# Local attention on one core: the squares of the last unit and the exponential of the first group change places on ScalarE

**Trace summary.** The page is one execution under the profiler, slowest core; times in us unless marked ns, Lnnn a source line. Parts: engine busy times, 40 slices in busy tenths (PEclk is TensorE's granted clock), DMA queues, the critical chain, the costliest instruction groups (busy, mean ns, idle before and its releaser), DMA issues. The chain is left out here.

```text
span 2338.7 us, 79410 instructions
## 1 busy us (share of the span) xinstructions
PE 2112.5 (90%) x28692; PEld 1618.0 (69%) x28692; DVE 1606.6 (69%) x3862; ACT 1197.7 (51%) x2449; POOL 943.1 (40%) x1551
## 2 busy tenths in 40 slices
PE   5988888888876999999999979959999999999799
PEld 3555555555544777777777769847777777777698
DVE  3677777777744777777777757647777777777576
ACT  1566666666643444444444448624444444444486
POOL 1455555555533333333333305533333333333055
PEclk7899999999966999999999989969999999999899
DMA  4000000000001111111111101111111111111011
GB/s 144 2 1 0 0 0 0 0 0 0 0 1 29 30 28 27 27 27 27 27 27 27 25 22 34 38 30 29 28 27 27 27 27 27 27 27 25 22 34 38
DMA packets 68463, 54.96 MB, mean 24 GB/s; under 512 B 7520, under 2 KB 66320, under 8 KB 68240
## 3 DMA queue, kind: packets, MB, share of 16 engines
q1 hardware_dynamic: 68368, 53.69, 9.3%
HBM read 11.73 MB, written 8.39 MB: 9 GB/s over the span
## 5 line engine op out<-in xcount | busy, mean ns | idle before, releaser
L822 POOL TENSOR_TENSOR b_unit_all<-b_rot_c,b_rot_s 128x256 f32<-128x256 f32 x512 | 387.9, 778 | 812.6 <-DVE b_rot_s L1092 510.7
L573 DVE TENSOR_REDUCE a_row_max<-quad 128x2 f32<-128x256 f32 (+1 forms) x512 | 261.3, 552 | 106.7 <-PE quad L429 103.5
L1091 DVE TENSOR_TENSOR b_rot_c<-bank,b_tab_c 128x512 f32<-128x512 f32 x256 | 176.6, 690 | 220.8 <-ACT b_sq_all L1204 214.0
L295 POOL TENSOR_SCALAR_AFFINE_SELECT a_probs<-a_probs 128x256 f32<-128x256 f32 x512 | 196.7, 408 | 266.9 <-ACT a_probs L702 265.4
L702 ACT ACTIVATE a_probs<-quad 128x768 f32<-128x768 f32 x256 | 207.7, 811 | 173.9 <-PE quad L441 152.4
L1204 ACT ACTIVATE b_sq_all<-bank 128x512 f32<-128x512 f32 x256 | 152.5, 596 | 266.7 <-PE bank L874 266.7
L1055 DVE TENSOR_REDUCE b_row_max<-quad 128x4 f32<-128x512 f32 (+1 forms) x256 | 198.9, 819 | 107.2 <-PE quad L923 107.2
L1185 ACT ACTIVATE b_probs<-quad 128x1280 f32<-128x1280 f32 x128 | 158.7, 1240 | 177.8 <-PE quad L953 177.8
L872 PE MATMUL bank<-b_hT_hi,b_w_qk_hi 128*128 128x256 f32 x512 | 175.2, 342 | 38.1 <-DVE b_rot_s L1092 25.4
L1092 DVE TENSOR_TENSOR b_rot_s<-bank,b_tab_s 128x512 f32<-128x512 f32 x256 | 174.3, 681 | 0.0
L1108 DVE TENSOR_TENSOR b_heads<-b_unit_all,b_rep 128x512 f32<-128x512 f32 x256 | 164.3, 683 | 0.0
(11 more groups left out here) (181 smaller groups left out, 5698.0 us busy)
## 6 DMA issues: line engine op xcount, KB each, us to landing
b_rep<-b_rn SPq DMA_DIRECT2D x256, 128.0 KB, 2.6
out<-c_res SPq DMA_DIRECT2D x64, 128.0 KB, 1.8
xa<-L_attn_x_dram SPq DMA_DIRECT2D x32, 128.0 KB, 2.2
b_sq_all<-b_w_qk_dram SPq DMA_DIRECT2D x3, 512.0 KB, 3.3
a_sel_raw<-a_sel_dram SPq DMA_DIRECT2D x1, 1024.0 KB, 8.0
b_sq_all<-b_w_v_dram SPq DMA_DIRECT2D x3, 256.0 KB, 3.5
b_w_o<-b_w_o_dram SPq DMA_DIRECT2D x3, 256.0 KB, 3.7
c_w<-c_w_dram SPq DMA_DIRECT2D x2, 342.0 KB, 3.1
```

The source lines that it names most:

```text
L295: nc.gpsimd.affine_select(out=diag, in_=diag, pattern=[[0, 2], [1, 128]], compare_op=ALU.is_ge, fill=0.0, base=0, channel_multiplier=-1).t ...
L573: nc.vector.tensor_reduce(row_maxs[par][:, i, h:h + 2], pair_s[:, :, cols], AX.X, ALU.max).then_inc(max_set, 1)
L822: nc.gpsimd.tensor_tensor(g["unit"][u][:, half, :], g["rot_c"][u % 2][:, half, :], g["rot_s"][u % 2][:, 1 - half, :], ALU.add).then_inc(s_ ...
L1091: nc.vector.tensor_tensor(g["rot_c"][u % 2][:], src, g["tab_c"][:, u % 2], ALU.mult).then_inc(s_["rot"], 1)
```

**Old kernel.**

| | us |
|---|---|
| time, median of 3 | 2334.59 |
| lowest, highest | 2332.44, 2339.84 |
| profiled execution, its own time | 2340.28 |
| profiled execution, span | 2338.7 |
| TensorE busy in the span | 2112.5 (90%) |
| VectorE busy | 1606.6 (69%) |
| ScalarE busy | 1197.7 (51%) |
| GpSimd busy | 943.1 (40%) |

**Reference program.**

```python
q, k, v = split(shift_token(x) @ wqkv)
q = l2norm(q) * qs                    # t / max(norm(t), 1e-12)
k = l2norm(k) * ksc
q, k = rotary_xpos(q, k)
# windows of 64 tokens; each looks at itself and the one before
sim = einsum('bhwid,bhwjd->bhwij', bq * 8.0, bk)
attn = softmax(where(mask, -big, sim))
x = x + merge_heads(einsum('bhwij,bhwjd->bhwid', attn, bv)) @ wo
```

**Change tried.** On ScalarE, in each period of the window stage, the squares of unit 3 of sequence `p + 1` are issued ahead of the exponential of group 0 of sequence `p - 1`, and no longer behind it. No other engine's order changes.

```diff
@@ in ScalarE's period of window_stage
                     set_hT(p + 2)
                 if live(p):
                     set_v(p, 0, par)
+                if live(p + 1):
+                    square(p + 1, 3)
                 if live(p - 1):
                     exp_group(p - 1, 0)
-                if live(p + 1):
-                    square(p + 1, 3)
                 if live(p):
                     set_v(p, 1, par)
                 if live(p + 2):
```

**Outcome.** New time over old: 0.9916, so faster.

| | kernel before | changed kernel |
|---|---|---|
| time, median of 4 | 2336.88 us | 2318.35 us |
| lowest, highest | 2332.44, 2339.84 us | 2317.02, 2319.54 us |
| ratio to the kernel before | | 0.9916 (95% interval 0.9903 to 0.9929) |
| profiled execution, its own time | 2340.28 us | 2318.14 us |
| profiled execution, span | 2338.7 us | 2316.5 us |

The account below looks back on a forecast made before the run. The prediction took TensorE to bound the kernel in local attention; 64 sequence passes times 0.23 us, 15 us, came off 2334.6 us to give 2319.6 us. It predicted 2320 us, with a range of 2308 to 2335.

Parts of the forecast that it names:

- the wait of the scores: TensorE's next scores, wanting the banks at 1020.0, wait for the exponential's end at about 1020.05 and start at about 1020.2.
- What sets the pace: Local attention: TensorE sets the pace, busy for 195.18 us of 200 us at a granted clock of 1.00.
- The main cause: TensorE's head sums wait for ScalarE's last squares; starting at about 1019.0 instead of 1019.43, worth 0.4 us a sequence.
- What is given back: Next scores on TensorE: nearly half of the gain is lost to a new wait, about 0.23 us a sequence left.
- The sum: Window stages: 64 sequence passes (32, two layers) times 0.23 us is 15 us; 2334.6 - 15 = 2319.6.
- The rest of ScalarE: Value copies and next input's high part slip about 1 us; logarithm moves from 1021.09 to about 1021.2, off TensorE's path.
- The other side: Exponential ends 0.5 us later than counted, scores start 0.25 us past their old start: 16 us more, 2350 us; slower 0.12.

**Why the prediction was right.**

The prediction was 2320 us; the kernel took 2318.35 us, 0.9916 of the kernel before. The mechanism held, and one term, the wait of the scores, was about twice its measured size. That the absolute time is met within 2 us is in part luck: the forecast gain was 15 us and the measured one 18.5 us, but it was taken off 2334.6 us, while the median of the kernel before was 2336.9 us.

- **What sets the pace.** It said that TensorE does, in the window stage. Right: with VectorE's rotation of the last unit delayed again to where it was before the change, and a little more, the kernel took 2320.4 us (0.9927 of the kernel before) and kept its gain, although the logarithm of the norms then also came later than before the change; with TensorE's head sums delayed in the same manner and VectorE left alone it took 2345.8 us (1.0039).
- **The main cause.** It said that the head sums would start 0.4 us earlier in each sequence pass, because the squares they need no longer stand behind an exponential of 1.24 us on ScalarE. Right, and this is the cause of the measured gain: the head sums started 1.05 us behind the last matmul of the projection instead of 1.46 us, 0.41 us earlier, and when they were put back by 0.56 us the kernel lost 10 us against the kernel before, 64 times the 0.15 us by which they then came later than there. The prediction read this wait as 32.0 us over 64 passes, 0.5 us each; the starts give 0.41 us each, 26 us.
- **What is given back.** It said that the next scores would wait for the later exponential, and that nearly half of the gain would go there, 0.23 us being left. The mechanism was right: with the exponential moved one place further back, the scores started 1.84 and 1.74 us behind the head sums instead of 1.05 and 1.14 us and the kernel took 2361.9 us; with half of the exponential put into ScalarE's idle time ahead of the squares, they started 1.00 us behind and it took 2312.5 us. The term that was mis-sized is this wait: it cost 0.05 and 0.14 us in periods of the two kinds in turn, about 0.1 us and not 0.2 us. The start of the head sums had been taken as about 1.03 us behind the last matmul of the projection, and measured was 1.05 us; the start of the scores as about 2.23 us behind it, and measured were 2.10 and 2.19 us. The hand-over from the end of the exponential to the scores, taken as 0.12 us from the one that the trace showed between the squares and the head sums (0.13 us by its rows), was 0.05 us in one kind of period and 0.15 us in the other, and the end of the exponential lay 0.03 us earlier than counted.
- **The sum.** 64 times 0.23 us was 15 us; the starts give a mean of 0.31 us, 20 us, and the two window stages became 9.6 and 9.9 us shorter, 19.5 us together. The medians differ by 18.5 us. With half of the exponential ahead of the squares the two stages became another 6.1 us shorter, which is the price of the wait.
- **The rest of ScalarE.** It said that copying the values and the high part of the next input would slip by about 1 us. The high part slipped by 0.7 us (2.41 us behind the last matmul of the projection instead of 1.70), and TensorE did not wait for it. It said that the logarithm of the norms would start 0.1 us later; it started 0.4 us earlier (2.72 us behind, before 3.12), since before it had waited 0.99 us for VectorE, and VectorE was now ahead. Neither set TensorE's pace.
- **The other side.** The prediction's way to a slower kernel was that the exponential would end 0.5 us later than counted, and the scores pass their old start. That did not happen. The kernel with one copy of 0.6 us more ahead of the exponential shows what it costs: the scores passed their old start by 0.43 and 0.33 us, and it took 26 us more than the kernel before.

**What to carry to other kernels.**

Where two results of one engine are wanted by the pacing engine, order them by when it wants them, not by when their inputs come: the exponential's input was ready 0.7 us before that of the squares, but its result was wanted 1 us later. Before such a swap, add up the new end of the piece that is moved back and compare it with the start of its consumer in the same timeline, for here 0.6 us more would have turned the gain into a loss. If the swap leaves the engine idle ahead of the urgent piece, as much of the other piece as fits into the gap can be cut off and put there.

**What the runs showed of the hardware.**

- A wait's name and its price differ. Before the scores the trace named the exponential 32 times, 15.4 us (4 of them, 2.3 us, before the change too), but by the starts it cost about 6 us in 64 passes; where the exponential moved out of the way the same idle time was called "issue" (27.7 us, 64 times). Of two passes that followed each other in the changed kernel, the one where the trace named the exponential had lost 0.05 us, and the one where it did not had lost 0.14 us.
- The idle time that a line view gives for a matmul line counts weight loads and multiplications each: before the head sums it fell by 53.2 us, where by the starts TensorE gained 26 us.
- Cutting the exponential in two was nearly free: one of 1280 elements takes 1.24 us and two of 640 take 0.70 us each, 0.16 us more work, and the second half began 0.1 us before the end of the squares ahead of it (squares from 1012.05 to 1012.65, half at 1012.55). The Trainium skill (ScalarE: Activation LUTs, What ACT_TABLE_LOAD costs) gives 186 ns and 0.833 ns an element for an activation with immediate scale and bias, and an overlap of about 93 ns. By these figures an estimate for 1280 and for 640 elements is 1.25 and 0.72 us; the trace, with 1.24 and 0.70 us, agrees within 3%, and with 0.10 us on the overlap.
- The hand-over from ScalarE's exponential to TensorE's scores took 0.05 us in one period and 0.15 us in the next, in the changed kernel, and the same two values came in two periods of the kernel with the exponential one place further back. Why the two kinds of period differ was not tried.
